# GpSimd computes the lower half of the product's split in the coded feed-forward stage

**Profile.** One profiled execution on the slowest core, in us unless ns is written; L12 is line 12 of the kernel. 1 busy time (PEld: TensorE's weight loads), 2 busy tenths in 40 slices (PEclk: granted clock), 3 DMA queues, 4 the chain that ended last, 5 costly groups with the idle time before them and its releaser, 6 DMA issues. The chain is left out here.

```text
span 1502.1 us, 23416 instructions
## 1 busy us (share of the span) xinstructions
PE 1374.9 (92%) x8176; PEld 1115.6 (74%) x8176; DVE 987.1 (66%) x1743; ACT 751.8 (50%) x1524; POOL 324.5 (22%) x215
## 2 busy tenths in 40 slices
PE   4999999999999768999999999789979999999976
PEld 4888888888888546776776776567768888888864
DVE  6888888888787667778778778667413332333346
ACT  4767677677777557547547457353122212221152
POOL 4010010100110026447447357100010111101010
PEclk9999999999999879999999999899989999999988
DMA  3200000000000021101101000110020000100003
GB/s 147 84 1 2 0 0 0 0 0 0 0 0 1 1 86 43 43 15 56 42 14 56 31 11 0 32 32 1 0 84 14 28 28 15 41 0 1 1 15 112
DMA packets 12881, 38.95 MB, mean 26 GB/s; under 512 B 1952, under 2 KB 2336, under 8 KB 12320
## 3 DMA queue, kind: packets, MB, share of 16 engines
q1 hardware_dynamic: 12832, 38.30, 7.4%
HBM read 34.10 MB, written 4.19 MB: 25 GB/s over the span
## 5 line engine op out<-in xcount | busy, mean ns | idle before, releaser
L773 POOL TENSOR_TENSOR cU<-cU,cW 128x512 f32<-128x512 f32 x112 | 182.5, 1629 | 179.7 <-DVE cW L863 179.7
L929 PE MATMUL PB<-XTH,Q 128*128 128x512 f32 x448 | 189.2, 422 | 28.7 <-DVE cU L863 16.3
L802 ACT ACTIVATE cT<-PB,cturn_act 128x512 f32<-128x512 f32 x224 | 142.2, 690 | 102.1 <-PE PB L931 101.8
L330 ACT ACTIVATE PR<-PB,nmx 128x128 f32<-128x128 f32 (+1 forms) x512 | 174.3, 430 | 36.2 <-DVE nmx L421 33.9
L931 PE MATMUL PB<-XTL,Q 128*128 128x512 f32 x448 | 178.5, 398 | 0.0
L929 PEld LDWEIGHTS PB<-XTH,Q 128*128 128x128 f32 x448 | 85.3, 190 | 83.5 <-DVE cU L863 21.8
L1045 DVE TENSOR_TENSOR HFb<-PB,SGb 128x512 f32<-128x512 f32 x40 | 27.7, 692 | 174.6 <-ACT SGb L1024 174.6
L421 DVE TENSOR_REDUCE nmx<-PB 128x2 f32<-128x512 f32 (+1 forms) x192 | 128.5, 684 | 18.0 <-PE PB L524 10.0
L63 PE MATMUL PB<-XTH,GUHb 128*128 128x512 f32 x320 | 125.6, 393 | 8.2 <-POOL GULb L1003 8.2
L268 POOL TENSOR_TENSOR RA<-RA,RB 128x512 f32<-128x512 f32 x32 | 45.0, 1406 | 391.8 <-DVE RB L396 391.8
L64 PE MATMUL PB<-XTL,GUHb 128*128 128x512 f32 x320 | 125.4, 392 | 0.0
(11 more groups left out here) (202 smaller groups left out, 3295.0 us busy)
## 6 DMA issues: line engine op xcount, KB each, us to landing
craw<-in_gu SPq DMA_DIRECT2D x14, 512.0 KB, 3.2
rawb<-in_gu SPq DMA_DIRECT2D x10, 512.0 KB, 3.5
X<-in_x SPq DMA_DIRECT2D x8, 512.0 KB, 3.2
out<-eY SPq DMA_DIRECT2D x8, 512.0 KB, 2.8
craw<-in_d SPq DMA_DIRECT2D x7, 512.0 KB, 3.3
cscl<-in_sd SPq DMA_DIRECT2D x7, 512.0 KB, 4.1
X<-in_wqkvo SPq DMA_DIRECT2D x3, 1024.0 KB, 6.6
rawb<-in_d SPq DMA_DIRECT2D x5, 512.0 KB, 3.5
```

The source lines that it names most:

```text
L330: ins = nc.scalar.activation(PR[:, j, h * w:(h + 1) * w], SC[j][:, h * w:(h + 1) * w], ACT.Exp, bias=nmx[:, j, h:h + 1])
L773: nc.gpsimd.tensor_tensor(U[:, s % 2, g, :], U[:, s % 2, g, :], W[:, g, :], ALU.add).then_inc(s_sum, 1)
L802: nc.scalar.activation(T[:, g, k, :], PB[k][:, :], ACT.Identity, scale=scale(turn_act, s, g, k)).then_inc(s_t, 1)
L929: nc.tensor.matmul(PB[k][:, :], Q[:, slot, g, k, :], XTH[:, k, tok], start=True, stop=False)
```

**Timings so far.**

- median of 3 runs: 1502.56 us (1496.83 to 1503.87)
- span of the profiled execution: 1502.1 us
- TensorE busy: 1374.9 us (92%)
- vector engine busy: 987.1 us (66%)
- ScalarE busy: 751.8 us (50%)
- GpSimd busy: 324.5 us (22%)
- GpSimd sums, line 773: 112 of 1629 ns
- TensorE idle ahead of the first of each pair of coded matmuls, line 929: 28.7 us, of which 16.3 us ended by the vector engine's line 863

**Computes.**

```python
def dequant(q, s, g=128):
    O, In = q.shape
    return (q.reshape(O, In // g, g).astype(s.dtype) * s[:, :, None]).reshape(O, In)

x = layernorm(x0)                                  # 2048 x 512
gate = silu(x @ dequant(gate_q, gate_s).T)         # 1792 hidden features
up = x @ dequant(up_q, up_s).T
out = x0 + (gate * up) @ dequant(down_q, down_s).T
```

**Modification.** The subtraction HL = HF - HH moves from the vector engine's instructions to GpSimd's. GpSimd takes the one of unit s - 1 after both sums of unit s (and after the scaling of the down weights in unit 1, ahead of their lower half in unit 3), and the last one at the end of the chunk. Since HF's buffer is now read by another engine, the vector engine's multiplication waits for the subtraction of two units before; the semaphore starts two counts higher for that.

```diff
@@ gpsimd
+            def split(i, s):
+                h = s if s < 4 else 4 + s % 2
+                pool.wait_ge(s_hhi, i * 8 + (s + 1))
+                nc.gpsimd.tensor_tensor(HL[:, h, :], HF[:, s % 2, :], HH[:, h, :].bitcast(F32),
+                                        ALU.subtract).then_inc(s_hlo, 1)
...
                     if s == 1:
                         pool.wait_ge(s_cvt, i + 1)
                         nc.gpsimd.tensor_tensor(w32[:, :], w32[:, :], scl[:, :], ALU.mult).then_inc(s_mul, 1)
+                    if s > 0:
+                        split(i, s - 1)
                     if s == 3:
...
+                split(i, 7)
             looped(pool, body)
@@ vector
             def times_up(i, s):
                 dve.wait_ge(s_silu, i * 8 + (s + 1))
                 dve.wait_ge(s_sum, i * 16 + (2 * s + 4))
+                dve.wait_ge(s_hlo, i * 8 + (s + 1))
                 nc.vector.tensor_tensor(HF[:, s % 2, :], U[:, s % 2, 1, :], SG[:, s % 2, :],
                                         ALU.mult).then_inc(s_h, 1)
-
-            def split(i, s):
-                h = s if s < 4 else 4 + s % 2
-                dve.wait_ge(s_hhi, i * 8 + (s + 1))
-                nc.vector.tensor_tensor(HL[:, h, :], HF[:, s % 2, :], HH[:, h, :].bitcast(F32),
-                                        ALU.subtract).then_inc(s_hlo, 1)
...
-                        if s > 0:
-                            split(i, s - 1)
                     elif step[0] == "finish":
                         times_up(i, 7)
-                        split(i, 7)
@@ tensor
-            for s, n in ((s_t, 2), (s_u, 2), (s_sum, 2), (s_dn, 16), (s_xadd, 4)):
+            for s, n in ((s_t, 2), (s_u, 2), (s_sum, 2), (s_hlo, 2), (s_dn, 16), (s_xadd, 4)):
...
-                        pe.wait_ge(s_hlo, i * 8 + 4 + t + 1)
+                        pe.wait_ge(s_hlo, i * 8 + 4 + t + 3)
```

**Effect.** Change in run time: +1.2%.

The kernel after the change took 1519.16 us (median of 4 runs, 1517.36 to 1520.07), against 1502.78 us before in the same comparison: ratio 1.0116, 95% interval 1.01 to 1.0133. The change cost about 16 us.

A forecast was written before the change was run, and what follows sets the result against it. The prediction took GpSimd and two-input vector operations, excluding each other ahead of each chunk's first down step, as the bound; 3.0 us more in each of 7 chunks, 21 us, gave 1523 us, range 1512 to 1533 us.

The forecast's parts named there:

- The size of 21 us: Whole kernel: the change was to cost 3.0 us in each of 7 chunks, 21 us in all.
- the price of 0.70 us: Five units ahead of each chunk's first down step: each needs 4.54 us instead of 3.84 us, 0.70 us more.
- That GpSimd and a vector operation with two SBUF inputs exclude each other: Units ahead of the first down step: a GpSimd sum takes 1.66 to 1.68 us beside such an operation, 1.31 us alone.
- That times simply add: Each unit after the change: three GpSimd operations of 1.31 us plus one vector operation of 0.61 us make 4.54 us.
- with nothing left on GpSimd's side: Units before the change: sums every 1.92 us, 1.31 plus 0.61 us, so 3.84 us a unit without spare GpSimd time.
- That the freed vector time buys nothing: Each unit: the 0.61 us freed is worthless, as the product waits for GpSimd's sum and then meets the subtraction.
- 3.0 us a chunk in 7 chunks: Ahead of each chunk's first down step: 5 x 0.70 = 3.5 us, taken as 3.0 us for slack at the start.
- The rival that was priced at 1490 us: Engines overlap and the lighter vector engine returns most of TensorE's 16.3 us idle time; chance of faster 0.07.

**Why the prediction was right.**

The forecast was 1523 us (1512 to 1533), slower by more than 0.5%; measured were 1519.16 us against 1502.78 us. The direction held, and so did its reason, that GpSimd and the vector engine exclude each other and that a third GpSimd operation costs more than the freed vector time brings. The size of 21 us was a good quarter above the 16.4 us found, and that it came so near is in part luck: the price of 0.70 us that it put on each unit of a chunk was found in none of them.

**The main cause** is the length of the subtraction in GpSimd's queue. With the operation on GpSimd cut to 32 of 512 columns, and all else as in the change, the kernel took 1497.7 us, so that 21.5 us went with the length alone. GpSimd needs 1.30 us for what the vector engine did in 0.68 us, and after the change it works through a chunk's units almost without a pause: 0.76 us idle in 29 us. The five units ahead of a chunk's first down step (a unit is 128 hidden features of 512 tokens, with two GpSimd sums), each counted from its first GpSimd sum to that of the next, take 26.43 us instead of 23.84 us.

**That GpSimd and a vector operation with two SBUF inputs exclude each other** was read from the lengths of single operations and is shown. When the silu was put into PSUM, so that the vector product read only one SBUF tile, all 30 such products took at most 0.68 us (up to 2.94 us with both inputs in SBUF), those five units took 24.06 us in place of 26.43 us, and the kernel with the change took 1504.16 us, 15.0 us less. The Trainium skill, GPSIMD Engine Reference, section Specifications, says that GpSimd's SBUF interfaces are shared with VectorE, with contention by vector instructions in a two-port mode or with two SBUF inputs; the traces agree, with these two times of the product.

**That times simply add, so that each meeting costs the vector operation's 0.61 us,** was too much. A meeting stretches the GpSimd operation by 0.4 to 0.45 us (1.73 against 1.28 to 1.30 us). When both engines did the subtraction the kernel took 1529.71 us, and the vector engine's share of that was 10.5 us where full addition asks for 5 x 0.61 x 7 = 21 us.

**That each of the five units costs 0.70 us more** (4.54 us in place of 3.84 us) did not hold. In one chunk they took 5.89, 3.91, 5.90, 3.91 and 4.23 us before and 7.21, 3.73, 7.30, 3.71 and 4.48 us after. The whole loss stands in the two units in which GpSimd also scales the down weights or takes their lower half (1.32 and 1.40 us) and in the last one (0.25 us); the other two became about 0.2 us shorter. The 3.84 us were read as GpSimd's sum and one vector operation, 1.31 + 0.61 = 1.92 us, twice, "with nothing left on GpSimd's side". But GpSimd stood idle for 0.24 us ahead of these sums until the vector engine's W came, while the vector engine, with a product at 807.32 us and a subtraction at 809.23 us, had no gap:

```profile
807.91 0.74 DVE L863 SCALAR_TENSOR_TENSOR cU<-PB,cturn_dve,cT 128x512 f32<-128x512 f32 x1
808.58 0.73 DVE L863 SCALAR_TENSOR_TENSOR cW<-PB,cturn_dve,cT 128x512 f32<-128x512 f32 x1
```

Its three operations to a sum take 809.23 - 807.32 = 1.91 us as well. Both readings give the same figure, and by these rows it was the vector engine that set the pace there before the change.

**That the freed vector time buys nothing** was half right. With the subtraction left out altogether the kernel took 1495.37 us, so the removal alone is worth 6.7 us; the operation on GpSimd costs 23.8 us on top, and the difference is the slowdown. In the changed kernel the freed time shows as waiting: the vector engine waits up to 2.4 us for a GpSimd sum.

**The term that was mis-sized** is 3.0 us a chunk in 7 chunks. The first chunk, in which the normalisation runs as well, lost 1.6 us, and the other six lost 2.5 us each: 1.6 + 6 x 2.5 = 16.6 us, against 16.5 us for the coded stage in the two profiled executions. One reason can be read: a part of the price had been paid before. In the pair of units 3 to 5 GpSimd got two subtractions more, about 2.5 us back to back, and the pair became only 11.01 - 9.81 = 1.20 us longer, since GpSimd's idle time in it fell from 0.74 to 0.26 us and two of its operations are stretched where four were. At GpSimd's two long operations the vector product took 2.35 to 2.4 us before and 2.01 and 0.87 us after. That reading was not tested by itself, and why the first chunk lost less is open.

**The rival that was priced at 1490 us** (the engines overlap, and the lighter vector engine lets TensorE go on) did not hold: the engines exclude each other. With the exclusion at the product taken out of the kernel before, it took 1495.24 us, but even then the move costs 8.9 us.

**What to carry to other kernels.**

An operation moved to an engine with a low share of busy time over the whole program (22% here) can still make that engine the one that sets the pace in its stage: look at the idle time ahead of that engine's instructions in the part of the loop that TensorE waits in, 0.24 us a sum here, before giving it more, and add up each unit by itself, since the price fell on the units that were already full of its work. Where the same operation on the same shape takes 1.3 us in one place and 1.7 us in another, look for a second engine at work at that moment; here it was the vector engine with two SBUF inputs. Putting one input of the vector operation into an idle PSUM bank took 6.9 us off the kernel before, as much as leaving the subtraction out altogether (6.7 us).

**What the runs showed of the hardware.**

- The stretch is not the same for both sides. A vector product that meets a GpSimd operation already running ends only after that operation (started at 809.26 us behind one that ran from 808.32 to 810.72 us, it ended at 811.27 us); a GpSimd operation that meets a vector operation grows by about 0.4 us. In the chunk shown after the change the waiting product got its turn each time between two GpSimd operations that stand back to back, and the second one then took 1.73 us in place of 1.3 us (2.84 in place of 2.40 us for the long one). Not always: in the run with the change and the silu in PSUM one product in each of six chunks, with both inputs in SBUF, took 2.28 to 2.94 us; one of 2.28 us lasted past the subtraction it met and the whole of the next sum, which ran its 1.32 us undisturbed.
- A GpSimd subtraction takes 0.25 us for 32 columns and 1.30 us for 512, so by a straight line through the two about 0.18 us are fixed and each column costs 2.2 ns (1.05 us for 480 columns); that gives 2.4 us for 1024 columns, and the operation on 1024 columns took 2.40 us. The Trainium skill, GPSIMD Engine Reference, section Elementwise — side-by-side cycle accounting, gives a two-input GpSimd operation of 2048 columns as 1.96 times as long as on the vector engine; here it is 1.30 against 0.68 us, 1.9 times, so the trace agrees.
- Idle time in front of matmuls understates what TensorE loses. Matmuls that run on are 0.23 us apart but are shown with 0.39 us each, so that the first 0.16 us of a wait don't appear. In the chunk above TensorE's busy time rose from 53.92 to 55.43 us although the work was the same (225 and 226 matmuls in the records).
